# Fused attention: three two-bank PSUM slots in rotation for natural and transposed scores

## What was changed

The six banks of scores become three slots of two banks, `pair_ps[0..2]`, that rotate from unit to unit. In a unit one slot holds both natural lots, one after the other, and the other two hold the next unit's two pairs of transposed scores. The natural slot of a unit is the one that held pair 0 of its own transposed scores, so its first lot waits for that pair's exponential (not in units 3 and 7, where the rotation starts anew). The first lot stands between the two gathers in every unit, the second after the transposed scores. A lot now counts once, and VectorE reduces its two banks in one instruction. The maxima are turned after both gathers, and the next group's transposed scores wait for both copies of the turned maxima. VectorE masks pair 1 and GpSimd pair 0. ScalarE takes the two exponentials one right after the other, and its copy of the maxima stands at the head of units 3 and 7. The value projection works in lots of two chunks instead of one. The diff, without the preamble and the parts of `misc_a` and `misc_b` that only follow the new counts:

```diff
--- before.py
+++ after.py
@@ -116,11 +118,10 @@
         def bank(name):
             return ctx.enter_context(nc.psum_tensor(f"{name}_{tag}", [P, 512], F32))
 
-        st_ps = ctx.enter_context(nc.psum_tensor(f"st_ps_{tag}", [P, 4, 512], F32))
-        nat_ps = ctx.enter_context(nc.psum_tensor(f"nat_ps_{tag}", [P, 2, 512], F32))
+        pair_ps = [ctx.enter_context(nc.psum_tensor(f"pair_ps{i}_{tag}", [P, 2, 512], F32)) for i in range(3)]
         out_ps = bank("out_ps")
         misc = bank("misc")
-        max_ps = nat_ps[KROWS:STACK, :, :].rearrange("p a n -> p (a n)").bitcast(BF16).rearrange("p (h n) -> p h n", h=HPG)
+        max_ps = pair_ps[0][KROWS:STACK, :, :].rearrange("p a n -> p (a n)").bitcast(BF16).rearrange("p (h n) -> p h n", h=HPG)
         miscb = misc[:].bitcast(BF16)
 
         w_in, wv_in, waits_passed = sem("w_in"), sem("wv_in"), sem("waits_passed")
...
@@ -160,6 +161,18 @@
                 return b, 0, 1, nats_of[u]
             return b + 1, 1, (1 if u == UNITS - 1 else 0), ([] if last else nats_of[u])
 
+        def place(u):
+
+            return (u - (CH - 1)) % CH
+
+        def nat_slot(u):
+
+            return pair_ps[(1 + place(u)) % 3]
+
+        def st_slot(u, pair):
+
+            return pair_ps[(2 + place(u) + pair) % 3]
+
         def nat_count(n, g):
 
             return n * NATS + g * NPG
...
@@ -290,10 +303,10 @@
 
                 if not (first and u < 2):
                     pool.wait_ge(gathered, b * UNITS + u - 1)
-                pool.wait_ge(exp_done, (b * UNITS + u + 1) * 2)
+                pool.wait_ge(exp_done, (b * UNITS + u) * 2 + 1)
                 pool.wait_ge(mask_ready, (b + 1) * NMASK)
                 nc.gpsimd.tensor_tensor(
-                    masked[:, u % 2, 2:4, :], probs[:, u % 2, 2:4, :],
+                    masked[:, u % 2, 0:2, :], probs[:, u % 2, 0:2, :],
                     maskT[p][:, 0, u % CH, :].rearrange("p (a n) -> p a n", a=1).broadcast_to([P, 2, N]),
                     ALU.mult).then_inc(pool_mask_done, 1)
 
...
@@ -386,7 +399,7 @@
                 act.wait_ge(st_done, (b * UNITS + u) * 2 + pair + 1)
                 if pair == 0 and not (first and u < 2):
                     act.wait_ge(gathered, (b * UNITS + u - 1) * R)
-                nc.scalar.activation(probs[:, u % 2, 2 * pair:2 * pair + 2, :], st_ps[:, 2 * pair:2 * pair + 2, :],
+                nc.scalar.activation(probs[:, u % 2, 2 * pair:2 * pair + 2, :], st_slot((u - 1) % UNITS, pair)[:],
                                      ACT.Exp, scale=SCALE).then_inc(exp_done, 1)
 
             take_x(0)
...
@@ -419,6 +432,10 @@
                         take_out(b - 1, 1)
                     if u == 4:
                         take_out(b, 0)
+                    if u == 3:
+                        take_max(b, p, 1)
+                    if u == 7 and not last:
+                        take_max(b + 1, 1 - p, 0)
                     if u == 2 and not first:
                         take_back(b - 1)
                     if u == 3 and not first:
...
@@ -431,13 +448,9 @@
                         for k in range(NMASK // 2, NMASK):
                             take_mask(b + 1, 1 - p, k, first)
                     exp_next(0)
+                    exp_next(1)
                     if u == 6 and b2:
                         take_rest(b + 2)
-                    if u == 2:
-                        take_max(b, p, 1)
-                    if u == 6 and not last:
-                        take_max(b + 1, 1 - p, 0)
-                    exp_next(1)
                     if u == 3 and b2:
                         take_x(b + 2)
                     if u == 4 and not last:
...
@@ -467,27 +480,29 @@
                 dve.wait_ge(v_ready, 3)
             dve.wait_ge(v_fill, 6 if general else 4)
 
-            def take_v(n, p, c, first=False):
-                dve.wait_ge(v_done, n * CH + c + 1)
-                if c == 0 and not first:
+            def take_v(n, p, s, first=False):
+                dve.wait_ge(v_done, n * VT + s + 1)
+                if s == 0 and not first:
                     dve.wait_ge(gathered, (n - 1) * UNITS * R)
                 t0 = 1 if general else 0
-                nc.vector.tensor_tensor(v_stat[p][:, c, t0:T, :, 0:DH],
-                                        misc[:, 0:NV * D].rearrange("p (t h d) -> p t h d", t=NV, d=DH),
-                                        bv_rows[:].rearrange("p t (h d) -> p t h d", d=DH), ALU.add).then_inc(v_ready, 1)
-
-            def take_nat(n, g, k):
-
-                for j in range(2):
-                    c = 2 * (k % 2) + j
-                    dve.wait_ge(nat_done, 2 * (nat_count(n, g) + k) + j + 1)
-                    nc.vector.tensor_reduce(row_max[:, g, k // 2, c:c + 1], nat_ps[:, j, :], AX_X, ALU.max).then_inc(nat_used, 1)
+                for j in range(VS):
+                    last = nc.vector.tensor_tensor(
+                        v_stat[p][:, s * VS + j, t0:T, :, 0:DH],
+                        misc[:, j * NV * D:(j + 1) * NV * D].rearrange("p (t h d) -> p t h d", t=NV, d=DH),
+                        bv_rows[:].rearrange("p t (h d) -> p t h d", d=DH), ALU.add)
+                last.then_inc(v_ready, 1)
+
+            def take_nat(n, g, k, slot):
+
+                dve.wait_ge(nat_done, nat_count(n, g) + k + 1)
+                c = 2 * (k % 2)
+                nc.vector.tensor_reduce(row_max[:, g, k // 2, c:c + 2], slot[:], AX_X, ALU.max).then_inc(nat_used, 1)
 
             def split_max(n, g):
 
                 m = row_max[:, g].rearrange("p h c -> p c h")
                 i = (n * HG + g) * 3
-                dve.wait_ge(nat_used, 2 * (nat_count(n, g) + NPG))
+                dve.wait_ge(nat_used, nat_count(n, g) + NPG)
                 dve.wait_ge(max_turned, n * HG + g)
                 nc.vector.tensor_scalar(max_part[:, :, :, 0], m, -1.0, None, ALU.mult).then_inc(max_step, 1)
                 dve.wait_ge(max_step, i + 1)
...
@@ -534,74 +549,54 @@
...
             def step(b, p, first=False, last=False, b2=True, b3=True):
+                for u in range(UNITS):
+                    n, _, g, nats = nats_in(u, b, last)
+                    slot = nat_slot(u)
+                    if not last:
+                        if general and u == 1:
+                            take_v(b + 1, 1 - p, 1, first)
+                        if general and u == 3:
+                            take_v(b + 1, 1 - p, 3, first)
+                    if u == 2 and not first:
+                        normalise(b - 1, 1)
+                    if u == 6:
+                        normalise(b, 0)
+                    if not general:
+                        mask_unit(b, p, u, 1, 0, first)
+                    for k in nats[0:1]:
+                        take_nat(n, g, k, slot)
+                    if u == 3:
+                        take_max(b, p, 1)
+                    if u == 7 and not last:
+                        take_max(b + 1, 1 - p, 0)
+                    if not last:
+                        if u == 0:
+                            take_v(b + 1, 1 - p, 0, first)
+                        if u == 1:
+                            take_v(b + 1, 1 - p, 2 if general else 1, first)
+                    for k in nats[1:2]:
+                        take_nat(n, g, k, slot)
                     if u == 2:
                         split_max(b, 1)
                     if u == 6 and not last:
                         split_max(b + 1, 0)
...
+                    for r in range(R if general else 0):
+                        for pair in range(2):
+                            mask_unit(b, p, u, pair, r, first)
                     if u == 3 and not general and not last:
                         note_adj(b + 1)
 
...
@@ -621,9 +616,12 @@
                 pe.wait_ge(xT_ready, n + 1)
                 nc.tensor.matmul(misc[:], (wq, wk)[t][:], xT[:], start=True, stop=True).then_inc(qk_done, 1)
 
-            def project_v(n, c):
-                nc.tensor.matmul(misc[:, 0:NV * D], xT[:, c * P:(c + 1) * P],
-                                 wv[:].rearrange("p t n -> p (t n)"), start=True, stop=True).then_inc(v_done, 1)
+            def project_v(n, s):
+                for j in range(VS):
+                    c = s * VS + j
+                    last = nc.tensor.matmul(misc[:, j * NV * D:(j + 1) * NV * D], xT[:, c * P:(c + 1) * P],
+                                            wv[:].rearrange("p t n -> p (t n)"), start=True, stop=True)
+                last.then_inc(v_done, 1)
 
             def turn_mask(n, k):
                 pe.wait_ge(adj_cast, n * CASTS + (k // 2 + 1 if general else CH))
...
@@ -636,6 +634,8 @@
 
             def turn_max(n, g):
                 pe.wait_ge(max_parts, n * HG + g + 1)
+                if not (isinstance(n, int) and n == g == 0):
+                    pe.wait_ge(exp_done, (n * HG + g) * CH * 2)
                 for h in range(HPG):
                     for c in range(CH):
```

(161 more changed lines are left out.)

31 lines of the change are left out of this document (removed).

## The computation

```python
q = (src @ Wq + bq).reshape(Bb, Nn, h, dh).transpose(0, 2, 1, 3)
k = (src @ Wk + bk).reshape(Bb, Nn, h, dh).transpose(0, 2, 1, 3)
scores = jnp.einsum('bhid,bhjd->bhij', q, k) / np.sqrt(dh)
attn = jax.nn.softmax(scores, axis=-1)
out = jnp.zeros_like(q)
for r in range(Wv.shape[0]):
    v_r = (src @ Wv[r] + bv[r]).reshape(Bb, Nn, h, dh).transpose(0, 2, 1, 3)
    mask = (adj_matrix == r)[:, None]
    out = out + jnp.einsum('bhij,bhjd->bhid', attn * mask, v_r)
attn_out = out.transpose(0, 2, 1, 3).reshape(Bb, Nn, Dm) @ Wo + bo
```

## Baseline

| what | value |
|---|---|
| median of 3 runs | 1347.16 us |
| the profiled execution's own time | 1354.29 us |
| its span in the trace | 1352.5 us |
| granted TensorE clock, mean over the span | 0.964 |
| PE busy over the span | 1191.9 us (88%) |
| DVE busy | 983.0 us (73%) |
| ACT busy | 758.1 us (56%) |
| POOL busy | 696.7 us (52%) |
| PE busy from 410 to 515, 515 to 620 and 620 to 725 us | 97.77, 96.33 and 97.71 of 105.00 us each |
| DVE busy in the same three stretches | 88.94, 90.39 and 93.80 us |
| POOL busy in the same three stretches | 71.37, 73.97 and 71.35 us |
| granted clock in the same three stretches | 1.00 |

### One profiled run, no edit

The page is one execution under the profiler, slowest core; times in us unless marked ns, Lnnn a source line. Parts: engine busy times, 40 slices in busy tenths (PEclk is TensorE's granted clock), DMA queues, the critical chain, the costliest instruction groups (busy, mean ns, idle before and its releaser), DMA issues. The chain is left out here.

```text
span 1352.5 us, 23502 instructions
## 1 busy us (share of the span) xinstructions
PE 1191.9 (88%) x7244; PEld 600.9 (44%) x7244; DVE 983.0 (73%) x2170; ACT 758.1 (56%) x1129; POOL 696.7 (52%) x464
## 2 busy tenths in 40 slices
PE   5599999999999999999999856999659999999995
PEld 2123233333323332333233314777536677677674
DVE  2588888888988888888888824555247777878762
ACT  2356675666666666656675524555246657557551
POOL 4257666676676676667766335555102233333342
PEclk9999999999999999999999977999879999999998
DMA  4815536534752555265435013222132232222210
GB/s 108 147 40 101 97 89 112 85 93 86 132 86 83 96 103 96 88 109 91 99 76 85 17 35 95 93 79 71 52 114 96 81 94 86 92 93 75 81 47 24
DMA packets 88186, 115.82 MB, mean 86 GB/s; under 512 B 9664, under 2 KB 61248, under 8 KB 88128
## 3 DMA queue, kind: packets, MB, share of 16 engines
q1 hardware_dynamic: 88128, 115.12, 38.0%
HBM read 81.54 MB, written 33.55 MB: 85 GB/s over the span
## 5 line engine op out<-in xcount | busy, mean ns | idle before, releaser
L295 POOL TENSOR_TENSOR masked_f<-probs_f,maskT_f 128x1024 f32<-128x1024 f32 x128 | 309.2, 2420 | 221.9 <-ACT probs_f L389 190.9
L484 DVE TENSOR_REDUCE row_max_f<-nat_ps_f 128x1 f32<-128x512 f32 x512 | 325.5, 681 | 70.5 <-PE nat_ps_f L675 68.8
L389 ACT ACTIVATE probs_f<-st_ps_f 128x1024 f32<-128x1024 f32 x256 | 251.3, 1023 | 91.4 <-PE st_ps_f L688 90.2
L515 DVE TENSOR_TENSOR masked_f<-probs_f,maskT_f 128x1024 f32<-128x1024 f32 x128 | 232.8, 1819 | 5.6 <-issue 3.3
L675 PE MATMUL nat_ps_f<-k_stack_f,q_stack_f 96*128 96x512 bf16 x512 | 174.1, 399 | 56.0 <-DVE row_max_f L484 34.7
L675 PEld LDWEIGHTS nat_ps_f<-k_stack_f,q_stack_f 96*128 96x128 bf16 x512 | 40.1, 98 | 243.6 <-DVE row_max_f L484 171.9
L705 PE MATMUL out_ps_f<-masked_f,v_stat_f 128*32 128x512 f32 x1024 | 142.9, 608 | 2.1 <-POOL masked_f L295 2.0
L705 PE MATMUL out_ps_f<-probs_f,v_stat_f 128*32 128x512 f32 x1024 | 139.6, 618 | 0.5
L688 PE MATMUL st_ps_f<-q_stack_f,k_stack_f 99*128 99x512 bf16 x512 | 134.4, 381 | 0.4
L277 POOL TENSOR_SCALAR adj_is_f<-adj_in_f 128x512 bf16<-128x512 int32 x64 | 124.2, 1942 | 4.9 <-DMA adj_in_f<-in_adj 4.9
L1598 DVE SCALAR_TENSOR_TENSOR g_tm<-g_a_ps,g_col,g_a 128x512 f32<-128x512 f32 x128 | 86.9, 742 | 25.4 <-ACT g_col L1424 17.2
(11 more groups left out here) (140 smaller groups left out, 1940.1 us busy)
## 6 DMA issues: line engine op xcount, KB each, us to landing
adj_in_f<-in_adj SPq DMA_DIRECT2D x16, 1024.0 KB, 5.6
g_neg<-neg SPq DMA_DIRECT2D x32, 512.0 KB, 3.4
part<-qk_part_f SPq DMA_DIRECT2D x16, 768.0 KB, 3.3
q_stack_f<-part SPq DMA_DIRECT2D x96, 128.0 KB, 6.4
k_stack_f<-part SPq DMA_DIRECT2D x96, 128.0 KB, 7.1
neg<-neg_out_f SPq DMA_DIRECT2D x16, 512.0 KB, 10.8
x_in_f<-in_x SPq DMA_DIRECT2D x16, 256.0 KB, 2.9
attn<-attn_sb_f SPq DMA_DIRECT2D x16, 256.0 KB, 2.1
```

Of the source, the lines that this page charges most:

```text
L295: nc.gpsimd.tensor_tensor(masked[:, u % 2, 2:4, :], probs[:, u % 2, 2:4, :], maskT[p][:, 0, u % CH, :].rearrange("p (a n) -> p a n", a=1). ...
L389: nc.scalar.activation(probs[:, u % 2, 2 * pair:2 * pair + 2, :], st_ps[:, 2 * pair:2 * pair + 2, :], ACT.Exp, scale=SCALE).then_inc(exp_d ...
L484: nc.vector.tensor_reduce(row_max[:, g, k // 2, c:c + 1], nat_ps[:, j, :], AX_X, ALU.max).then_inc(nat_used, 1)
L515: nc.vector.tensor_tensor(masked[:, slot, 2 * pair:2 * pair + 2, :], probs[:, u % 2, 2 * pair:2 * pair + 2, :], maskT[p][:, r, u % CH, :]. ...
```

## A guess before measuring

TensorE was taken to set the pace; per batch -1.6 - 0.5 + 1.0 - 0.5 = -1.6 us, over 16 batches -26 us, giving 1321 us, in 8 cases of 10 between 1297 and 1345 us.

## Timing with the edit

Run time went up by 2.0%.

The kernel after takes 1375.36 us (median of 4 runs, 1373.77 to 1377.73), the kernel before 1347.60 us in the same comparison: a ratio of 1.0204, with a 95% interval of 1.0174 to 1.0234. The change costs about 27.8 us, where 26 us of gain were forecast.

What follows compares the result with a forecast made beforehand.

Steps and rivals of the forecast that it cites:

- the first three terms of the sum: TensorE, per batch: reduced-slot wait 1.6 us less, lots issued together 0.5 us less, exposed maxima handover 1.0 us more.
- the fourth: VectorE and GpSimd masks: GpSimd gets the earlier pair, later pair no later; 0.5 us a batch gained from unseparated stalls.
- The wait for a reduced natural slot: TensorE's wait for a reduced natural bank: second lot comes over 2 us later, so 2.0 us a batch falls to 0.4.
- Lots that go out together: TensorE's natural lots, formerly two separated matmuls, go out together: an estimated 0.5 us a batch gained.
- The handover of the maxima: Units 3 and 7: scores wait for the turned maxima, 1.7 us against 0.7 today, so 1.0 us a batch more.
- the slot term: TensorE's wait for a reduced natural bank, predicted to fall from 2.0 to 0.4 us a batch, a 1.6 us gain.
- The way to the other side: Rival: shared slots cost some 0.3 us in each of 128 units, 38 us, about 1359 us; slower by over 0.5%: 0.12.

Runs made afterwards that it cites:

- the four waits: The kernel after plus four waits on GpSimd: unit 6's mask until VectorE has normalised; units 3 and 7's masks and unit 6's last q/k splitting until the maxima are split; 1348.19 us.

## Review

### Why the prediction was wrong

The forecast was 1321 us, 26 us faster; measured were 1375.4 us, 28 us slower. The main cause is that the change moved GpSimd's instructions onto VectorE's split of the row maxima (four operations on 16 elements a partition), which TensorE waits for. GpSimd's mask came earlier, as it needs the first exponential of its unit and no longer the second, and a group's last natural lot came later, behind the scores. A step of the split beside GpSimd's mask stood until that ended: up to 2.04 us instead of 0.18. With GpSimd made to wait for the end of the split, and for VectorE's turn at the mask of unit 6, and nothing else changed, the kernel took 1348.2 us, the time of the kernel before, and the split's first step took 0.182 us in the median instead of 0.718. GpSimd held VectorE up as long in the kernel before (an estimated 88 us in either kernel), but mostly in its masks, and in the split once a batch, for 0.80 us; what the meetings cost depends on what waits behind them.

Of the 54 us between forecast and time, the meetings in the split and in the mask of unit 6 are 27 us. The rest are gains that did not come, about 18 us from the first three terms of the sum (1.6 + 0.5 - 1.0 us a batch) and 8 us from the fourth, since without the meetings the kernel only matched the one before.

The steps one by one:

- **"The later pair's exponential and mask start no later than before, and GpSimd, the slower at masking, now gets the earlier pair; I give that 0.5 us for stalls that the trace doesn't separate."** This step failed: it counted a gain of 0.5 us a batch, and the runs showed a loss of 1.7 (27.2 us in 16 batches, which the four waits on GpSimd gave back). It asked whether each mask starts soon enough, and not what else VectorE does at that moment. The loss was 0.8 us in each of thirteen batches and 7 to 8 us in each of two more. The trace did separate the stalls: in the kernel before, VectorE's mask took 1.22 us in some units and 2.56 in others, and the split's first step 0.18 or 0.80.
- **The wait for a reduced natural slot, 2.0 us a batch, falls to 0.4.** It fell from 13.8 to 10.7 us of 315, from 2.0 to 1.6 us a batch (to 1.5 with the four waits), so this term was too large by 1.1 us a batch. The forecast gave the second lot of a slot time enough, but VectorE masks and normalises first, and it then waits for the second lot in turn: its waits for natural scores rose from 23.7 to 43.1 us of 315. With reduces by single banks they fell to 30.7 us while the kernel gained 4 us at most, so this wait is not the loss either.
- **Lots that go out together, 0.5 us a batch.** TensorE was busy 71.9 us for 222 natural matmuls before and 64.7 us for 212 after, which makes 0.6 us a batch. The size agrees; no run shows what it gave in time.
- **The handover of the maxima, 1.0 us a batch more.** TensorE waited 4.6 us of 315 for the maxima before and 15.0 us after, 0.7 and 2.2 us a batch. The forecast of 1.0 us is about right without the meetings, 10.8 us or 1.6 a batch with the four waits, and too small with them. That this wait is the loss was the first theory behind the result, and it fell: with turning and copying of the maxima left out of both kernels, the changed one was still 38 us slower (1346.8 against 1308.6 us).
- **A wait that the sum left out.** The first natural lot of unit 3 now stands ahead of the masked gather and so asks earlier for the next batch's `k_stack`. TensorE waited 5.5 us of 315 for its load after the change, and 6.9 us with the four waits, 1.0 us a batch; before there was no such wait. With the 1.1 us of the slot term that makes 2.1 us a batch, against 1.1 us that the first three terms lost without the meetings; a wait for the split maxima, 3.5 us of 315 or 0.5 a batch before, is gone in return. These are estimates from the lists of waits; no run took this wait out.
- **The way to the other side.** The text named shared slots that tie TensorE to ScalarE and VectorE by 0.3 us in every unit, and 1359 us. Such waits are there (the first natural lot waits 0.32 us for a reduce in units 0, 1 and 7), but with the meetings gone all waits and gains cancel. Its 1359 us were nearer to the outcome, by another mechanism.

Two more runs bear on it. With the pairs given back to the engines that had them before, the kernel took 1455.7 us: GpSimd's instructions then fell on the split of unit 6 in nine batches of over 55 us, and the split's first step took 1.18 us in the mean, 0.59 in the changed kernel. With VectorE's mask moved ahead of its normalising, the two batches of 54 us shrank to 48.8 us, like all the others, while other waits made the kernel 16 us slower.

Open stays how much each of the four waits gives by itself, which part of the change moved the meetings, why just two batches went wrong, and whether the kernel before would gain from such waits too; none was run. Without meetings in the split the new slots are worth nothing measurable (ratio 1.0000, 0.9979 to 1.0021), so they may even be slower than the old ones.

### What to carry to other kernels

Where VectorE and GpSimd both work from SBUF, a change of order is to be read on their two timelines laid side by side, and the price of a meeting can be the whole rest of the other engine's instruction, however small the operation that waits. Such a hold is counted as busy time, so it stands in no list of waits: compare the shortest and the longest of one instruction. Both kernels had holds; the ones that cost time stood ahead of something that TensorE waited for. Put the engine with slack behind: four waits on semaphores that end VectorE's critical stretches cost next to nothing here (TensorE waited for GpSimd's mask once in the attention, 0.7 us) and brought back 27 us. And look at each batch by itself: 15 of 26 us sat in two batches, which the average of a window in mid-kernel hides.

### What the runs showed of the hardware

In the kernel after, a VectorE operation on 128x16 elements took 0.18 us with GpSimd idle and up to 2.04 us beside a GpSimd multiply or subtraction, and ended 0.02 to 0.05 us after it, in every such meeting of the traces. VectorE's 128x1024 mask took 1.21 to 1.23 us by itself, and 3.10 us when a GpSimd mask had begun 0.12 us ahead; begun first, it kept its 1.21 us and GpSimd's took up to 3.19 instead of 2.13 us. VectorE's reduce from PSUM was never held: all 256 of the kernel after took 1.209 to 1.226 us, many of them beside a GpSimd instruction.

GpSimd's comparison on 128x512 int32 (1.49 us) held less. A VectorE step that began 0.10 us behind its start took 0.53 us and ended 0.86 us ahead of its end, and the cast behind that took its 0.18 us beside it. (GpSimd's spans in a profile are rough; VectorE's own durations carry this.)

The Trainium skill, page "SBUF — State Buffer", section "Who interferes with whom", states that the two engines share a pair of SBUF ports under an exclusive lock, "Whoever issues first gets the shared pair for the whole instruction" (said there of VectorE's two-port modes), and that a reduce on this chip never contends. The meetings with GpSimd's multiplies and subtractions and the reduces agree; those with the comparison do not show a hold to its end.

The difference between a good and a bad order was tiny. In an ordinary batch of the kernel after, VectorE's mask of unit 6 started 0.01 us before GpSimd's and won; in batch 13 GpSimd started 0.12 us ahead, and the batch took 7 us more. The long batches carry a second cost: behind the stalls TensorE's granted clock was at its lower level, 1.2 GHz, for a part of the time (a mean of 0.72 from 718 to 724 us and 0.70 from 724 to 730 us, with PE busy 4.72 and 3.29 of 6 us; 1.00 in the 6 us before), and the gather of 1.06 us took 1.94:

```profile
718.57 0.61 PE L670 MATMUL pair_ps_f<-k_stack_f,q_stack_f 96*128 96x512 bf16 x2 [1.68 <-DVE row_max_f L499]
...
727.77 1.86 PE L683 MATMUL pair_ps_f<-q_stack_f,k_stack_f 99*128 99x512 bf16 x4 [2.04 <-DVE q_stack_f L520]
...
730.41 1.94 PE L700 MATMUL out_ps_f<-probs_f,v_stat_f 128*32 128x512 f32 x8
```
